# A two-layer kernel's first layer laid out anew: experts on gathered tokens, convolution taps on VectorE, the next batch's front beside the old tail, loops unrolled

## The diff under test

The convolution becomes one projection of two matmul pairs per batch (`x_proj`), ScalarE's product with the last tap and three multiply-adds by VectorE on 1024 columns for each channel half (`conv`). `x_proj` of the next batch is issued inside the last units of the old one, and the next batch's silu, projections and softplus are interleaved with the old batch's mean, variance and output projection. The per-batch experts are gone. Instead the tokens of all batches are scattered by indirect DMAs to expert slots in DRAM during the units of batch 0, loaded back, passed through the eight experts between the units of batches 0 and 1 (`turn_slots`, `expert`, `slot_outs`), stored, and gathered to token order by sixteen indirect DMAs behind the units of batch 1 and sixteen behind those of batch 2. ScalarE scales them and takes the silu (`out_gates`). The output projection writes tokens on partitions, so the transposes behind it go. Batch 0 is normalised and projected ahead of the other three; routing follows its softplus. The statistics for the second norm are taken together at the end. State inputs have tiles of their own, and all loops of the layer are written out.

```diff
-            def conv(b, h, c):
-                for k in range(TAPS):
-                    i = M(ps[:, 4 * h + c, :], w_tap[:, k, h * P:(h + 1) * P],
-                          xnT_all[:, b, c * HALF + k:c * HALF + k + HALF], start=(k == 0), stop=(k == TAPS - 1))
-                if c == 1:
-                    i.then_inc(S("conv_ps"), 1)
...
-                def gate_out(e):
-                    if e >= 2:
-                        pe.wait_ge(S("xg_ready"), b * E + e - 1)
-                    for c in range(2):
-                        i = M(ps[:, 2 + 2 * (e % 2) + c, :], pick[:, e, :], gparts[:, cols[c]], start=True, stop=True)
-                    i.then_inc(S("gate_ps"), 1)
-                gate_out(0)
-                for e in range(E):
-                    if e + 1 < E:
-                        gate_out(e + 1)
-                    pe.wait_ge(S("xg_ready"), b * E + e + 1)
-                    for c in range(2):
-                        i = M(ps[:, 6 + c, :], w_e0[:, e, :], xg[e % 2][:, cols[c]], start=False, stop=(e == E - 1),
-                              skip_group_check=True)
-                    i.then_inc(S("ffn_done"), 1)
...
+            def b_load(n):
+                i = n % 4
+                sp.wait_ge(S("bx_ready"), n + 1)
+                if n % UNITS0 in (2, 3):
+                    sp.wait_ge(S("lost_ready"), 2 * (n // UNITS0) + 2)
+                    sp.wait_ge(S("softplus_step"), 6 * (n // UNITS0) + 6)
+                sp.dma_start(b_sb[i], b_dram[n % NS].partition_broadcast(P)).then_inc(S(f"b_loaded{i}"), 16)
+            for b in range(B):
+                b_store(b)
+                for n in range(4):
+                    b_load(b * UNITS0 + n)
+                if b == 1:
+                    sp.wait_ge(S("mix_ready"), 2)
+                    sp.dma_start(b_e0.rearrange("p e d -> p (e d)"), t["b_e0"].partition_broadcast(P)).then_inc(S("b_e0_loaded"), 16)
+                    for e in range(E):
+                        sp.wait_ge(S("slot_out"), e + 1)
+                        sp.dma_start(outs_dram[e * CAP0:(e + 1) * CAP0].rearrange("(j p) d -> p j d", p=P),
+                                     slots[:, 4 * e:4 * e + 4]).then_inc(S("outs_stored"), 16)
+                for n in range(4, UNITS0):
+                    b_load(b * UNITS0 + n)
+                if b == 0:
+                    sp.wait_ge(S("scattered_in"), 16 * B * NBLK)
+                    for e in range(0, E, 2):
+                        sp.dma_start(slots[:, 4 * e:4 * e + 8],
+                                     slots_dram[e * CAP0:(e + 2) * CAP0].rearrange("(j p) d -> p j d", p=P)).then_inc(S("slots_loaded"), 16)
...
+            def state_in(n):
+                b, h, i = n // UNITS0, n % UNITS0 // NS, n % 4
+                pool.wait_ge(S(f"b_loaded{i}"), 16 * (n // 4) + 16)
                 pool.wait_ge(S("hc_ready"), n + 1)
...
+                if n % UNITS0 == 0:
+                    pool.wait_ge(S("dtx0_ready"), b + 1)
+                    pool.wait_ge(S("yrstd_ready"), 2 * b)
+                if n % UNITS0 == NS:
+                    pool.wait_ge(S("dtx1_ready"), b + 1)
+                nc.gpsimd.tensor_tensor(h_sb[i], dtx[:, h], b_sb[i], ALU.mult).then_inc(S("bx_ready"), 1)
...
+            def scatter_in(k):
+                if k == 0:
+                    pool.wait_ge(S("zeroed"), 48)
+                    pool.wait_ge(S("slot_row_ready"), 1)
+                nc.gpsimd.indirect_dma_start(
+                    out=slots_dram, out_offset=bass.IndirectOffsetOnAxis(ap=slot_row[:, k:k + 1].bitcast(U32), axis=0),
+                    in_=slots[:, k, :], in_offset=None, bounds_check=2 * B * T - 1).then_inc(S("scattered_in"), 16)
+            def gather_out(b):
+                if b == 0:
+                    pool.wait_ge(S("outs_stored"), 16 * E)
+                for k in range(NBLK):
+                    nc.gpsimd.indirect_dma_start(
+                        out=xn_all[:, b, k, :], out_offset=None, in_=outs_dram,
+                        in_offset=bass.IndirectOffsetOnAxis(ap=slot_row[:, b * NBLK + k:b * NBLK + k + 1].bitcast(U32), axis=0),
+                        bounds_check=2 * B * T - 1).then_inc(S("gathered_out"), 16)
...
+            scattered = counter()
+            for b in range(B):
                 for h in range(NH2):
...
+                    lost_part(b, h)
+                for n in range(UNITS0):
+                    state_in(b * UNITS0 + n)
+                    if n == 9:
+                        second_dtx(b)
+                    if b == 0 and n >= 3 and n % 3:
+                        scatter_in(next(scattered))
+                    if b == 2 and n in (5, 13):
+                        gated_sum(n // 8)
+                    if b == 2 and n in (17, 21):
+                        new_x(n // 4 - 4)
+                    if b == 3 and n == 5:
+                        gated_sum(2)
+                    if b == 3 and n == 13:
+                        new_x(2)
+                if b == 0:
+                    for k in range(next(scattered), B * NBLK):
+                        scatter_in(k)
+                if b == 1:
+                    gather_out(0)
+                    gather_out(1)
+                if b == 2:
+                    gather_out(2)
+                    gather_out(3)
...
+            def last_tap(b, h):
+                act.wait_ge(S("xp_ps"), 2 * b + h + 1)
+                if b:
+                    act.wait_ge(S("skip_ready"), 2 * b)
+                    act.wait_ge(S("dtx1_ready"), b)
+                A(xc[:, h], banks(2 * h, 2), ACT.Identity, scale=tap(0, h), bias=conv_b[:, h:h + 1]).then_inc(S("tap_ready"), 1)
+            def conv_out(b, h):
+                act.wait_ge(S("conv_done"), 3 * (2 * b + h + 1))
+                A(xc[:, h], xc[:, h], ACT.Silu).then_inc(S("xc_ready"), 1)
...
+            def out_gates(b):
+                act.wait_ge(S("gathered_out"), 16 * NBLK * (b // 2 * 2 + 2))
+                for k in range(NBLK):
+                    i = A(xn_all[:, b, k, :], xn_all[:, b, k, :], ACT.Silu, scale=g_tok[:, b * NBLK + k:b * NBLK + k + 1])
+                i.then_inc(S("g0_ready"), 1)
...
+            for b in range(B):
+                units(b)
+                more = b < B - 1
+                if more:
+                    last_tap(b + 1, 0)
+                    last_tap(b + 1, 1)
+                table(ACT.Silu)
+                keep_second_y(b)
+                if more:
+                    conv_out(b + 1, 0)
+                z_silu(b, 0)
+                z_silu(b, 1)
+                if more:
+                    conv_out(b + 1, 1)
+                y_squares(b, 0)
+                y_squares(b, 1)
+                if b == 1:
+                    out_gates(0)
+                    out_gates(1)
+                if b == 2:
+                    out_gates(2)
+                    out_gates(3)
+                logs_and_exps()
+                y_scale(b)
+                if more:
+                    keep_bc(b + 1)
+                    softplus(b + 1)
+                    keep_s(b)
+                if b == 0:
+                    for e in range(E):
+                        keep_slots(e)
...
+            def conv(b, h):
+                dve.wait_ge(S("tap_ready"), 2 * b + h + 1)
+                for j in range(1, TAPS):
+                    if j > 1:
+                        dve.wait_ge(S("conv_done"), 3 * (2 * b + h) + j - 1)
+                    i = V.scalar_tensor_tensor(xc[:, h, j:], banks(2 * h, 2)[:, 0:T - j], tap(j, h), xc[:, h, j:],
+                                               ALU.mult, ALU.add)
+                    i.then_inc(S("conv_done"), 1)
...
+            def slot_outs():
+                dve.wait_ge(S("b_e0_loaded"), 16)
+                for e in range(E):
+                    dve.wait_ge(S("slot_out_ps"), e + 1)
+                    V.tensor_tensor(slots[:, 4 * e:4 * e + 4], ps[:, 2 + e % 2, :].rearrange("p (j d) -> p j d", j=4),
+                                    over(b_e0[:, e], 1, 4), ALU.add).then_inc(S("slot_out"), 1)
+            def units(b):
+                n0 = UNITS0 * b
+                scan(n0)
+                for n in range(UNITS0):
+                    if n + 1 < UNITS0:
+                        scan(n0 + n + 1)
+                    times_c(n0 + n)
...
+            third_parts(0)
+            dve.wait_ge(S("b_params"), N_B)
+            route()
+            slot_rows()
+            for b in range(B):
+                units(b)
+                more = b < B - 1
                 if more:
...
+                    conv(b + 1, 0)
+                    conv(b + 1, 1)
+                centre(b)
+                scale_y(b)
+                mix(b)
+                if more:
+                    relus(b + 1)
+                    second_parts(b + 1)
+                    lost_halves(b + 1)
+                    step_sizes(b + 1, 0)
+                    first_dtx(b + 1)
+                    step_sizes(b + 1, 1)
+                    third_parts(b + 1)
+                if b == 0:
```

(213 more changed lines are left out.)

656 lines of the change are left out of this document (283 added, 373 removed).

## The computation

```python
xn = layernorm(x)
xz = xn @ W_in.T;  xp, z = xz[..., :256], xz[..., 256:]
xc = silu(causal_conv(xp, conv_w, taps=4) + conv_b)      # per channel
Bp, Cp = split(xc @ W_x.T)                               # 16 states each
dt = softplus(xc @ W_dt.T + b_dt)
h = exp(dt*A) * h + dt * b_t * x_t;  y_t = sum_s h * c_t  # scan over 1024 tokens
y = layernorm(y)*ln_g + ln_b + xc*D_param
s = (y * silu(z)) @ W_out.T
# gate: top-1 of 8 experts over all 4096 tokens, capacity 512 each, W 128x128
idx = argmax(softmax(xn @ wg));  loc = position of the token in its expert's queue
out = where(loc < 512, prob * (xn @ W[idx].T + b[idx]), 0)
x = x + s * silu(out)
# second layer (attention and expert-choice mixture) follows, not changed
```

## Where the time went without the edit

| | before |
|---|---|
| median of 3 executions | 1882.67 us (1882.55 to 1883.61) |
| the profiled execution, its span | 1882.92 us, 1880.7 us |
| busy: PE, DVE, ACT, POOL | 1501.9, 1426.0, 976.7, 631.1 us |
| mean granted TensorE clock | 0.925 of full speed |
| chain that ended last, by engine | PE 44%, DVE 27%, issue 15%, ACT 11% |
| instructions | 21677 |

### Its profile

One profiled execution on the slowest core, in us unless ns is written; L12 is line 12 of the kernel. 1 busy time (PEld: TensorE's weight loads), 2 busy tenths in 40 slices (PEclk: granted clock), 3 DMA queues, 4 the chain that ended last, 5 costly groups with the idle time before them and its releaser, 6 DMA issues.

```text
span 1880.7 us, 21677 instructions
## 1 busy us (share of the span) xinstructions
PE 1501.9 (80%) x7316; PEld 554.4 (29%) x7320; DVE 1426.0 (76%) x2293; ACT 976.7 (52%) x987; POOL 631.1 (34%) x363
## 2 busy tenths in 40 slices
PE   4877797688769876646688898888899998999866
PEld 4322332233224322232222232332333333332211
DVE  4499679967995899579888876787877687877711
ACT  1454355345533542310176766666665766667676
POOL 0156317613660475040051023632225522223110
PEclk9899999999999899765598998999999999999978
DMA  5054105402430342230012021122120311112111
GB/s 159 1 167 151 39 20 179 152 8 72 161 124 0 108 160 90 64 108 1 18 62 59 8 40 30 52 68 41 30 41 13 107 30 41 30 23 34 20 42 38
DMA packets 65582, 121.96 MB, mean 65 GB/s; under 512 B 9551, under 2 KB 35031, under 8 KB 65367
## 3 DMA queue, kind: packets, MB, share of 16 engines
q1 hardware_dynamic: 52956, 108.29, 18.2%
q0 software_dynamic: 12544, 12.59, 4.1%
HBM read 99.23 MB, written 23.72 MB: 65 GB/s over the span
## 4 chain that ended last, share of the span: by engine, by line
PE 44%; DVE 27%; issue 15%; ACT 11%; SPq 1%; DMA 1%; DVEq 0%; ACTq 0%
DVE top L1156 10%; PE ps L1612 9%; PE ps L1590 6%; ACT big L727 6%; PE ps L1600 4%; PE ps L1661 3%; PE ps L1331 3%; DVE hs L879 3%; PE ps L1671 3%; DVE hc L879 3%; DVE hc L887 3%; PE ps L1321 2%; PE ps L1384 2%; ACT ps L606 2%; PE ps L1489 2%
## 5 line engine op out<-in xcount | busy, mean ns | idle before, releaser
L1156 DVE TENSOR_REDUCE top<-ps 128x1 f32<-128x512 f32 x1024 | 646.8, 684 | 185.9 <-PE ps L1590 182.5
L727 ACT ACTIVATE big<-ps 128x1024 f32<-128x1024 f32 x512 | 493.7, 1027 | 321.7 <-PE ps L1600 319.9
L1590 PE MATMUL ps<-k_op,q_op 48*128 48x512 bf16 x1024 | 278.5, 412 | 80.0 <-DVE top L1156 73.3
L1612 PE MATMUL ps<-big,v_grp 128*32 128x512 f32 x2048 | 287.8, 635 | 4.7 <-ACT o_T L735 4.0
L1600 PE MATMUL ps<-q_op,k_op 51*128 51x512 bf16 x1024 | 206.1, 402 | 54.4 <-ACT big L727 39.1
L1321 PE MATMUL ps<-hc,ident 128*128 128x512 f32 x512 | 247.6, 608 | 0.0
L545 POOL DMA_INDIRECT acc_dram<-y_out,row x64 | 100.3, 1568 | 421.7 <-DVE y_out L1202 381.8
L606 ACT ACTIVATE ps<-dt_,a_neg 128x1024 f32<-128x1024 f32 x128 | 142.1, 1116 | 142.6 <-DVE hc L879 78.3
L462 POOL TENSOR_TENSOR hs<-xc,dA 128x1024 f32<-128x1024 f32 x64 | 153.2, 2396 | 115.8 <-DVE hc L887 63.9
L1590 PEld LDWEIGHTS ps<-k_op,q_op 48*128 48x128 bf16 x1024 | 66.1, 94 | 394.3 <-DVE top L1156 326.8
L1314 PE MATMUL ps<-bc,pick 96*128 96x512 bf16 x256 | 80.0, 395 | 116.8 <-DVE hc L887 116.8
(11 more groups left out here) (231 smaller groups left out, 1822.9 us busy)
## 6 DMA issues: line engine op xcount, KB each, us to landing
dA<-b_dram SPq DMA_DIRECT2D x128, 512.0 KB, 3.7
q_op<-ops_dram SPq DMA_DIRECT2D x32, 192.0 KB, 3.6
k_op<-ops_dram SPq DMA_DIRECT2D x32, 192.0 KB, 4.5
ops_dram<-qk_parts SPq DMA_DIRECT2D x7, 768.0 KB, 3.6
w<-in_w POOLq DMA_DIRECT2D x16, 256.0 KB, 3.7
ops_dram<-qk_parts SPq DMA_DIRECT2D x7, 512.0 KB, 4.5
x_all<-in_x SPq DMA_DIRECT2D x4, 512.0 KB, 6.4
places<-acc_dram SPq DMA_DIRECT2D x4, 512.0 KB, 4.0
```

The source lines that it names most:

```text
L727: A(big[r % 2][:, 2 * pair:2 * pair + 2].rearrange("p j c -> p (j c)"), banks(bank, 2), ACT.Exp, scale=HD ** -0.5).then_inc(S("exp_done"), 1)
L1156: V.tensor_reduce(top2[:, c, h * NBLK + k:h * NBLK + k + 1], b_, AX_X, ALU.max).then_inc(S("top_done"), 1)
L1590: M(bank("top_done", n + 1), q_op[r, o, k * P:(k + 1) * P], k_op[r, o, cols[c]], start=True, stop=True).then_inc(S("s_ps"), 1)
L1612: m = M(ps[32 * j:32 * j + 32, 3, :], v_grp[G % 2][:, k, j, :], big[r % 2][:, j, :], start=(k == 0), stop=(k == NBLK - 1), skip_group_chec ...
```

## A guess before measuring

It took VectorE to bound the units, with no gain there, and TensorE the passages between them. 1882.7 less 22 in the passages and 24 at the start gave 1836 us, range 1812 to 1864.

## On the chip

Faster: a run takes 4.0% less time than it did.

The kernel after took 1807.71 us (1807.34 to 1810.31, 4 runs) against 1882.61 us, a ratio of 0.9604 with a 95% interval of 0.9587 to 0.9621. The profiled execution's span fell from 1880.7 to 1805.5 us, 75.2 us.

The account below looks back on a forecast made before the run.

Parts of the forecast that it names:

- The passage before was taken as 61 us: Between one batch's units and the next, kernel before: three passages of 61 us, 183 together, falling to 161, 22 less.
- TensorE sets the old passage: Passages of the kernel before: PE (TensorE) was said to set their 61 us, with 56 us busy.
- Estimates of 63, 49 and 49 us: Lengths forecast for the first passage and the other two in the kernel after, together 161 us against 183.
- a base of 44 us: Each passage after: new order at 0.86 us per wide matmul, about 1.2 per wide vector operation, VectorE taking over at its end.
- 19 for the experts: First passage after: eight experts, a ping-pong of about 2.3 us each, bring 44 us to about 63, no gain.
- 5 for the small silus: Other passages after: ScalarE waits for sixteen gathers of 1043 ns and 16 small silus, about 5 us more: 49 us.
- wide vector operations were priced at about 1.2 us: Passages after: the price per wide vector operation used in estimating 44 us for a passage.
- Convolution on VectorE was named as removed TensorE work: Passages: 16 convolution matmuls of 0.86 us each fall to four on TensorE.
- a forecast of 24: Start of 96 us: batch 0 ahead, no 16 convolution matmuls before routing, first scan near 72 us, 24 less.
- The units were rightly left out: Units: VectorE busy 113.7 of 118 us, its scans and products left alone, extra DMAs fit on GpSimd; no gain counted.
- The end was called even: End of the layer: some transposes saved, statistics for four batches paid; no net change.
- The way to the slower side: GpSimd's scatters and gathers and the experts' DRAM trip stall VectorE some 20 us in three batches: 1893 us; slower chance 0.08.

## Review

### Why the prediction named the right side and missed the size

The kernel went from 1882.61 to 1807.71 us, and the forecast was 1836 us (its terms add up to 1836.7). The main cause of the gain is the three passages between the units of one batch and the next, which shrank by 52.3 us together, mainly because the next batch's projections now run in the time in which the old batch's tail leaves TensorE idle. With only the next batch's step-size and state projections put back behind the old output projection, on TensorE alone, the passages grew by 12, 15 and 16 us, and the kernel took 1850.49 us. That this is 43 of the 52.3 us does not leave only 9 for the removed work. In the kernel before, the convolution filled TensorE during these waits, so it had to go before the projections could take its place, and no run has the new order with both the old convolution and the old experts. With the whole front put behind the tail the kernel took 1890.49 us, no faster than before the change though every removed matmul was still gone; that order has less overlap than the kernel before and two table loads more per passage.

- **The passage before was taken as 61 us; it was 69 to 70.** This is the step that failed. The forecast used a stretch from 214 to 275 us, in which TensorE is busy nearly throughout, and called the 118 us around it units. But the last product of batch 0 ends at 218.5 us, and the first scan of batch 1 begins at 288.5: the stretch held 4.5 us of units and left out 13.5 us of passage, in which VectorE was busy 10.5 us with softplus and the experts' products and so looked much as it does in the units. Three passages of 208.8 us in place of 183 are 26 of the 28 us that were missed. The other differences add up to 3: 4.5 us more were gained by shorter passages after, 1.3 at the start and 0.4 in the units, and 3.2 were lost at the end.
- **That TensorE sets the old passage held for two thirds of it.** It was on the chain nearly without a break from 216.6 to 264.2 us. In the last 24 us VectorE's softplus and products, TensorE and ScalarE took turns.
- **The passages after came out near, but by luck.** Estimates of 63, 49 and 49 us met 59.3, 48.6 and 48.6. The forecast had a base of 44 us, 19 for the experts and 5 for the small silus. VectorE's work for the next batch ended 46.6 us into the first passage, the experts then held up the scan by 12.7 us, and the silus cost 2.0 us net in the others. So the base was too small and both additions too large. Part of the base's error is that wide vector operations were priced at about 1.2 us and three of VectorE's took 3.25 us in each passage, while others took 0.68 us.
- **The silus and the gathers.** Behind batches 1 and 2 the sixteen gathers of 1.02 us ended before ScalarE asked for them. Its sixteen small silus of 4.67 us stood in the chain, but VectorE's scaling behind them began 20.9 us after the last product, against 18.9 us in the first passage, which has none: there TensorE's four step-size matmuls of 3.43 us stood in the chain instead.
- **Removing the dense experts alone was worth less than their work.** Left out of the kernel before, they gave 6.2 to 7.2 us per passage, although their eight VectorE products take 9.7 us. GpSimd then waited for B rows whose DMAs could not start while softplus used their tiles. In the new kernel the first two rows no longer share a tile with softplus. No run separates what this is worth alone.
- **Convolution on VectorE was named as removed TensorE work, which holds.** Put back on TensorE in the new order it costs 10 to 11 us per batch, half in the units, where it delayed the last spread of C by 5 us, half in the passage. The whole kernel took 1846.36 us. These prices do not add up to the gain, since each is taken against a different order.
- **The start gained 25.3 us against a forecast of 24, both of its ends read 13 us too early.** The size is luck in that the two misreadings cancel. The old order of norms and routing in the new kernel moved the first scan by 10.4 us. Leaving out the dense experts before moved it by 5.7. The remaining 9.2 us agree with VectorE's wait for the slot positions, 12.98 us behind the convolution matmuls before and 3.54 us in the new kernel with the old order; the convolution alone was not put back in that order.
- **The units were rightly left out.** 108.6 and 108.7 us: the written-out loops and the scatters among the state inputs of batch 0 changed nothing, since VectorE was busy 106 of 109 us both times.
- **The end was called even and lost 3.2 us.** Statistics for four batches at once take 6.29 us where those of one took 1.64.
- **The way to the slower side did not come.** GpSimd's 64 new indirect transfers made VectorE wait nowhere in the units.

### What to carry to other kernels

Bound a stage by the instructions that define it, here the first scan and the last product, and not by where the busy shares seem to change. An error in the length of the old stage goes into the forecast whole, however well the new stage is estimated. Where one stage waits in a chain across engines, find the hole that the wait leaves on each engine and fill it with the next item's work: the same twelve matmuls stood nowhere in the chain inside the hole of the second and third passages, and made these 15 and 16 us longer behind it. The hole must be free: here the convolution had filled it before. When work is taken out of a passage, look for the next wait, such as a load that cannot start because its tile is shared.

### What the runs showed of the hardware

VectorE's subtraction of two SBUF tiles (128 x 1024 f32) took 3.25 us where a GpSimd operation was already running and 1.22 us where none was, and so did the third part of C on 32 partitions. Mostly the one that was already running kept its time and the other was held up. In the second passage the subtraction that began at 403.20 us, 0.94 us after a GpSimd operation, ended 1.08 us after that operation did. The next GpSimd operation had begun while the subtraction was running and ended 2.20 us after it, so it took 3.31 us instead of 2.33; and so on in turn. Where VectorE came first, its sum at 401.94 us kept its 1.22 us and GpSimd's operation, begun at 402.26, took 3.10 us. One pair went the other way: GpSimd's first softplus subtraction began at 393.54 us, during a VectorE operation, and took 3.85 us, while VectorE's next sum, begun at 393.97, took 1.21 us. Scans (2279 ns) and products by C (1193 ns), which read one operand from PSUM, kept their times while GpSimd was busy 94 of 109 us. Moving GpSimd's subtraction to VectorE brought the subtraction behind it to 1.23 us and shortened the passages by 2.1 to 3.5 us, although VectorE had 2.35 us more to do.

The Trainium skill, SBUF — State Buffer, section "Who interferes with whom", says that a VectorE instruction with two SBUF inputs contends with a GpSimd instruction that reads SBUF, and that contention on their shared ports is an exclusive lock. The trace agrees: each of the two finished only about its own full duration (1.22 us, 2.33 us) after the other had ended.

TensorE's clock fell with its idle time and it cost little. Its mean went from 0.925 to 0.901 of full speed. The stretch from 400 to 410 us of the kernel after, in which TensorE was busy 0.23 us, was granted 0.50, the level of 1.2 GHz, and so was the stretch from 410 to 420 us, in which units began; VectorE was still busy 10.00 of its 10 us. Where TensorE headed the chain it did cost: with the whole front behind the tail, four matmuls of the step-size projection took 5.98 us after an idle time of 7.44 us, against 3.60 us; the first 2.6 us of them were granted 0.50.
